# A fourth group of small tables looked up by one-hot matmuls for batch block 1, block 0's events placed anew, the MLP's middle products in column tiles and the last up products in four row tiles

## The diff under test

Group 3 is now made of four of the 1250-row tables (fields 0, 1, 6, 13). For block 1 alone it is looked up by one-hot, in ten chunks instead of eight, and its 16 gathers are left out there; in the other blocks it is gathered as before. All lookups for block 1 are placed in rounds 3 to 23 of block 0, with four chunks of each on ScalarE and the others on VectorE. The turns of block 0 and the preparation of the first lookups are re-ordered, and the cold ids and their table offsets come in one DMA. Each middle product of the MLP (128x128) is issued as four column tiles of 32. For the last block the up products are done in four row tiles of 32 rows by 128 samples, fed by one VectorE instruction (gamma and beta with the context) instead of ScalarE's four, and their relus are shared by ScalarE and VectorE; the out product waits for each half by itself.

```diff
+WIDE = (0, 1, 6, 13)
+WIDE_GROUP = HOT_GROUPS
+WIDE_TABLE_ROWS = 1250
+WIDE_CHUNKS = 10
+WIDE_BLOCKS = (1,)
 HOT_P = HOT_TABLE_ROWS // CHUNKS
 PARTS = 3
-ORDER = HOT + tuple(f for f in range(FIELDS) if f not in HOT)
+SMALL = HOT + WIDE
+ORDER = SMALL + tuple(f for f in range(FIELDS) if f not in SMALL)
...
-ACT_CHUNKS = 6
-DVE_CHUNKS = CHUNKS - ACT_CHUNKS
-BITE_UNITS = CHUNKS * PARTS
+DOUBLE = HOT_GROUPS + 1
+def chunks(k):
+    return WIDE_CHUNKS if k == WIDE_GROUP else CHUNKS
+def act_chunks(b, k):
+    if b == 1:
+        return 4
+    return 8 if k == WIDE_GROUP else 6
...
-BITES_FIRST = {**spread_out(0, 8, (6, 3, 3, 3, 3, 6)), **spread_out(1, 17, (15, 9)), **spread_out(2, 23, (9, 3, 3, 3, 3, 3))}
+def at_rounds(ahead, k, places, first=0):
+    return [(i, (ahead, k, first + n)) for n, i in enumerate(places)]
+BITES_FIRST = {**spread_out(0, 3, (3, 3, 3, 3, 6, 6)), **spread_out(1, 9, (3, 3, 3, 6, 9)),
+               **spread_out(2, 14, (3, 6, 6, 9)), **spread_out(WIDE_GROUP, 18, (3, 6, 3, 6, 6, 6))}
 BITES_LATER = {**spread_out(0, 7, (2, 2, 2, 2, 3, 2, 2, 2, 2, 3, 2)), **spread_out(1, 32, (2, 2, 3, 2, 3, 2, 3, 2, 3, 2)),
                **spread_out(2, 42, (2, 2, 3, 2, 3, 2, 3, 2, 3, 2))}
-AHEAD = {47: (2, 0, 0), 49: (2, 0, 1), 51: (2, 0, 2)}
-SQUARES_FIRST = {**{at: (1, 0, c) for c, at in enumerate((0, 2, 4, 6, 8, 10))},
-                 **{at: (1, 1, c) for c, at in enumerate((11, 12, 13, 14, 15, 16))},
-                 **{at: (1, 2, c) for c, at in enumerate((17, 19, 20, 21, 23, 24))}, **AHEAD}
-SQUARES_LATER = {**{at: (1, 0, c) for c, at in zip((3, 4, 5), (6, 8, 10))},
-                 **{at: (1, 1, c) for c, at in enumerate((12, 14, 16, 23, 25, 27))},
-                 **{at: (1, 2, c) for c, at in enumerate((35, 37, 39, 41, 43, 45))}, **AHEAD}
-EQUALS_FIRST = {4: (1, 0, 6), 6: (1, 0, 7), 14: (1, 1, 6), 16: (1, 1, 7), 21: (1, 2, 6), 22: (1, 2, 7)}
-EQUALS_LATER = {6: (1, 0, 6), 8: (1, 0, 7), 18: (1, 1, 6), 20: (1, 1, 7), 42: (1, 2, 6), 44: (1, 2, 7)}
-TURNS_FIRST = {FIRST_ROUND[g] - 1: g for g in range(HOT_GROUPS, GROUPS)}
+SQUARES_AHEAD = at_rounds(2, 0, (47, 49, 51))
+SQUARES_FIRST = (at_rounds(1, 0, (0, 1, 2, 3)) + at_rounds(1, 1, (4, 6, 8, 9)) + at_rounds(1, 2, (10, 11, 13, 14)) +
+                 at_rounds(1, WIDE_GROUP, (15, 16, 17, 18)) + SQUARES_AHEAD)
+SQUARES_LATER = (at_rounds(1, 0, (6, 8, 10), 3) + at_rounds(1, 1, (12, 14, 16, 23, 25, 27)) +
+                 at_rounds(1, 2, (35, 37, 39, 41, 43, 45)) + SQUARES_AHEAD)
+EQUALS_FIRST = (at_rounds(1, 0, (1, 2, 3, 5), 4) + at_rounds(1, 1, (8, 9, 10, 11), 4) +
+                at_rounds(1, 2, (13, 13, 14, 15), 4) + at_rounds(1, WIDE_GROUP, (16, 17, 18, 18, 20, 21), 4))
+EQUALS_LATER = at_rounds(1, 0, (8, 10), 6) + at_rounds(1, 1, (18, 20), 6) + at_rounds(1, 2, (42, 44), 6)
+TURNS_FIRST = {0: 3, 6: 4, 11: 5, 17: 6, 23: 7, 32: 8, 41: 9}
 TURNS_LATER = {FIRST_ROUND[g] - 3: g for g in range(HOT_GROUPS, GROUPS)}
+WIDE_SPLIT_AFTER = {"high": 9, "rest": 11, "middle": 12, "low": 14}
...
 def turns(b):
-    return TURNS_LATER if b else TURNS_FIRST
+    places = TURNS_LATER if b else TURNS_FIRST
+    return {i: g for i, g in places.items() if not (g == WIDE_GROUP and b in WIDE_BLOCKS)}
 def bites(b):
-    return {} if b + 1 == BLOCKS else BITES_LATER if b else BITES_FIRST
...
+LOOKUPS = [(0, k) for k in range(HOT_GROUPS)] + [(b + 1, bites(b)[i][0]) for b in range(BLOCKS) for i in sorted(bites(b))
+                                                 if bites(b)[i][1] == 0]
+LOOKUP_NO = {what: q for q, what in enumerate(LOOKUPS)}
+FIRST_CHUNK = [sum(chunks(k) for _, k in LOOKUPS[:q]) for q in range(len(LOOKUPS) + 1)]
+GATHERED_GROUPS = [[g for g in range(HOT_GROUPS, GROUPS) if (b, g) not in LOOKUP_NO] for b in range(BLOCKS)]
+GATHERS = [(b, g) for b in range(BLOCKS) for g in GATHERED_GROUPS[b]]
+GATHER_NO = {what: n for n, what in enumerate(GATHERS)}
+SAME_BEFORE = {(b, g): (max(n for n in range(b) if (n, g) in GATHER_NO), g) for b, g in GATHERS if b}
...
+            sp.dma_start(selector[:, :, :], select).then_inc(select_in, 16)
+            sp.dma_start(vectors_sb[:, :], vectors).then_inc(vectors_in, 16)
...
             load_weights(3)
+            load_hot_tables(WIDE_GROUP)
             load_dense(2)
             load_weights(4)
-            sp.dma_start(w1_sb[:, :], w1).then_inc(mlp_weights_in, 16)
+            for q in range(QUADS):
+                sp.dma_start(w1_sb[C * q:C * (q + 1), :], w1).then_inc(mlp_weights_in, 16)
             sp.dma_start(w2_sb[:, :, :], w2.rearrange("(m p) n -> p m n", p=P)).then_inc(mlp_weights_in, 16)
+            sp.dma_start(last_context_sb[:, :], last_context).then_inc(last_context_in, 16)
...
-            for b in range(BLOCKS):
-                if b == 1:
-                    pool.wait_ge(later_rows, 1)
-                for g in range(COLD_GROUPS):
-                    if b:
-                        pool.wait_ge(cold_windows, COLD_GROUPS * (b - 1) + g + 1)
-                    for t in range(TURNS):
-                        pool.indirect_dma_start(
-                            x_rows[:, g, t, :], None, cold_rows[:, :],
-                            bass.IndirectOffsetOnAxis(ap=rows_sb[:, b, g, t:t + 1], axis=0)
-                        ).then_inc(gathered[g], 16)
+            pool.tensor_tensor(rows_sb[:, 0, :, :], rows_sb[:, 0, :, :], first_rows, ALU.add).then_inc(first_rows_ready, 1)
+            pool.wait_ge(first_rows_ready, 1)
+            for b, g in GATHERS:
+                if b and g == GATHERED_GROUPS[1][0]:
+                    pool.wait_ge(later_rows_ready, 1)
+                if (b, g) in SAME_BEFORE:
+                    pool.wait_ge(cold_windows, GATHER_NO[SAME_BEFORE[b, g]] + 1)
+                for t in range(TURNS):
+                    pool.indirect_dma_start(
+                        x_rows[:, g - HOT_GROUPS, t, :], None, cold_rows[:, :],
+                        bass.IndirectOffsetOnAxis(ap=rows_sb[:, b, g - HOT_GROUPS, t:t + 1], axis=0)
+                    ).then_inc(gathered[g - HOT_GROUPS], 16)
...
+            def last_mlp():
+                b = BLOCKS - 1
+                square_centered(b)
+                take_root(b)
+                act.wait_ge(last_ups, 1)
+                for c in range(M1):
+                    act.activation(a1[:, c, 0:2 * LN].rearrange("p (q b) -> p q b", q=2),
+                                   t_ps[:, 0, :, c * LN:(c + 1) * LN], ACT.Relu, bias=const("b1", c)).then_inc(a1_ready, 1)
+                for m in range(M2):
+                    middle_relu(b, m, t_ps[:, 2, m, :])
+                store_out(b)
...
+            act.dma_start(ids_sb[:, 0:2, :, :], ids[:, 0:2, :, :]).then_inc(first_cold_ids_in, 16)
+            act.dma_start(first_ids[:, :], hot_ids[0:len(HOT), 0:BS]).then_inc(first_ids_in, 16)
...
+                    if b == 0 and i == WIDE_SPLIT_AFTER["rest"]:
+                        split_rest(WIDE_GROUP)
+                    if b == 0 and i == WIDE_SPLIT_AFTER["low"]:
+                        split_low(WIDE_GROUP)
...
             norm(BLOCKS - 1)
+            dve.wait_ge(normed, BLOCKS)
+            dve.wait_ge(last_context_in, 16)
+            dve.scalar_tensor_tensor(last_z[:, :], normed_sb[:, :], const("gamma"), last_context_sb[:, :], ALU.mult, ALU.add
+                                     ).then_inc(last_z_ready, 1)
+            dve.wait_ge(last_ups, 1)
+            for c in range(M1):
+                dve.tensor_scalar(a1[:, c, 2 * LN:4 * LN].rearrange("p (q b) -> p q b", q=2),
+                                  t_ps[:, 1, :, c * LN:(c + 1) * LN], const("b1", c), 0.0, ALU.add, ALU.max
+                                  ).then_inc(last_a1_ready, 1)
...
                 for unit in range(first, end):
                     c, part = divmod(unit, PARTS)
                     if part == 0:
-                        if b and c < ACT_CHUNKS:
+                        if b and c < act_chunks(b, k):
                             pe.wait_ge(act_hot, act_hot_count(q, c))
                         else:
                             pe.wait_ge(dve_hot, dve_hot_count(q, c))
                     for f in range(GROUP):
-                        last = pe.matmul(misc_ps[f * E:(f + 1) * E, :], hot_parts[:, GROUP * k + f, c, part, :],
-                                         one_hot[0:HOT_P, c, f, :], start=(unit == 0), stop=(unit == BITE_UNITS - 1))
+                        last = pe.matmul(misc_ps[f * E:(f + 1) * E, :], table_chunk(k, f, c, part),
+                                         one_hot[0:HOT_P, (FIRST_CHUNK[q] + c) % CHUNKS, f, :], start=(unit == 0),
+                                         stop=(unit == PARTS * chunks(k) - 1))
                     if part == PARTS - 1:
...
+            def middle(b, m, c, into):
+                for j in range(P // QUAD):
+                    last = pe.matmul(into[QUAD * j:QUAD * (j + 1), :], w2_sb[:, c, m * P + QUAD * j:m * P + QUAD * (j + 1)],
+                                     a1[:, c, :], start=(c == 0), stop=(c == M1 - 1))
```

(126 more changed lines are left out.)

252 lines of the change are left out of this document (126 added, 126 removed).

## The program it belongs to

```python
# ids: (2048, 40); tables: (rows, 32); W: (780, 32, 32); dense_w: (780, 16)
e = jnp.stack([tbl_f[ids[:, f]] for f in range(40)], axis=1)
t = jnp.einsum('bpe,pef->bpf', e[:, idx_i, :], W)       # all pairs i < j
p = jnp.einsum('bpf,bpf->bp', t, e[:, idx_j, :])
h = p @ dense_w + dense_b
z = (h - mean(h)) * rsqrt(var(h) + 1e-3) * gamma + beta
x = concatenate([z, dense_ctx], axis=1)                  # 16 + 16
x = maximum(x @ W_top1 + b_top1, 0)                      # 32 -> 512
x = maximum(x @ W_top2 + b_top2, 0)                      # 512 -> 256
y = x @ W_top3                                           # 256 -> 1
```

## The kernel as it stood

| | us |
|---|---|
| median of 3 runs (range) | 649.04 (648.26 to 654.22) |
| the profiled execution: its own time / its span | 653.95 / 652.2 |
| TensorE busy (matmul) | 614.2, 94% |
| VectorE busy | 544.3, 83% |
| GpSimd busy (448 indirect gathers) | 430.5, 66% |
| ScalarE busy | 259.5, 40% |
| share of the chain that ended last | PE 58%, POOL 29%, issue 9% |

### Profiler output for the unedited kernel

How to read it: one execution, slowest core, us unless ns; L and a number is a source line. 1 busy time by engine, 2 the same in 40 slices (tenths; PEclk the granted TensorE clock), 3 DMA queues, 4 the chain that set the end, 5 groups by cost and what they waited for, 6 DMA issues and landing times.

```text
span 652.2 us, 10996 instructions
## 1 busy us (share of the span) xinstructions
PE 614.2 (94%) x4676; PEld 176.0 (27%) x4676; DVE 544.3 (83%) x512; ACT 259.5 (40%) x189; POOL 430.5 (66%) x453
## 2 busy tenths in 40 slices
PE   2899889989999997999999999999999999999968
PEld 0422222222222221222322222222222232222222
DVE  2979778889999995589989999789989997799930
ACT  4477399560004933416762954525701001000022
POOL 5777777777777777777777777777777777710000
PEclk9979999999999998999999999999999999999978
DMA  5295001210000002020110002000000000000000
GB/s 147 75 256 155 15 15 46 46 14 15 13 14 14 15 14 48 15 45 15 21 38 15 14 15 48 14 14 14 15 14 14 14 14 15 14 4 1 1 1 0
DMA packets 23697, 20.85 MB, mean 32 GB/s; under 512 B 8264, under 2 KB 22756, under 8 KB 23648
## 3 DMA queue, kind: packets, MB, share of 16 engines
q0 software_dynamic: 14336, 7.37, 7.6%
q1 hardware_dynamic: 8312, 12.17, 6.8%
q10 hardware_dynamic: 1000, 0.60, 0.4%
HBM read 20.05 MB, written 0.06 MB: 31 GB/s over the span
## 4 chain that ended last, share of the span: by engine, by line
PE 58%; POOL 29%; issue 9%; DMA 1%; DVE 1%; ACT 1%; ACTq 0%; DVEq 0%; POOLq 0%
POOL x_rows L380 28%; PE t_ps L654 25%; PE h_ps L667 20%; PE misc_ps L638 4%; PE misc_ps L704 4%; PE t_ps L704 1%; PE t_ps L693 1%; DVE products L551 1%; PE misc_ps L712 1%; PE misc_ps L693 1%; DMA x_rows<-in_cold_rows,rows_sb 1%; DMA bases_sb<-in_bases 1%; ACT z_cat L451 0%; DVE sq_sb L562 0%; PE misc_ps L683 0%
## 5 line engine op out<-in xcount | busy, mean ns | idle before, releaser
L551 DVE TENSOR_TENSOR products<-t_ps,windows 128x1024 f32<-128x1024 f32 (+1 forms) x424 | 488.9, 1206 | 62.2 <-PE t_ps L654 59.5
L380 POOL DMA_INDIRECT x_rows<-in_cold_rows,rows_sb x448 | 429.9, 960 | 136.5 <-issue 135.9
L654 PE MATMUL t_ps<-windows,w_sb 32*128 32x512 f32 x1680 | 294.9, 648 | 13.0 <-DVE products L551 6.1
L667 PE MATMUL h_ps<-products,dw_sb 128*16 128x512 f32 x1680 | 226.1, 606 | 0.0
L654 PEld LDWEIGHTS t_ps<-windows,w_sb 32*128 32x128 f32 x1680 | 96.8, 186 | 166.9 <-issue 93.1
L418 ACT ACTIVATE one_hot<-hot_ids_h,vectors_sb 125x2048 bf16<-125x2048 f16 x54 | 107.4, 1989 | 12.4 <-PE misc_ps L638 12.3
L423 ACT ACTIVATE one_hot<-one_hot 125x2048 bf16<-125x2048 bf16 x54 | 103.1, 1910 | 1.6
L638 PE MATMUL misc_ps<-one_hot,hot_parts 125*32 125x512 bf16 x1152 | 80.4, 386 | 5.4 <-ACT one_hot L423 2.6
L667 PEld LDWEIGHTS h_ps<-products,dw_sb 128*16 128x16 f32 x1680 | 27.9, 95 | 163.9 <-issue 104.8
L638 PEld LDWEIGHTS misc_ps<-one_hot,hot_parts 125*32 125x32 bf16 x1152 | 33.3, 98 | 70.1 <-issue 49.0
L436 ACT ACTIVATE h_sb<-h_ps,vectors_sb 128x512 f32<-128x512 f32 x4 | 2.7, 687 | 110.2 <-PE h_ps L667 110.2
(11 more groups left out here) (34 smaller groups left out, 76.8 us busy)
## 6 DMA issues: line engine op xcount, KB each, us to landing
x_rows<-in_cold_rows,rows_sb POOLq DMA_INDIRECT x448, 2.4
hot_ids_h<-hot_ids_dram SPq DMA_DIRECT2D x9, 512.0 KB, 5.0
products<-in_tbl SPq DMA_DIRECT2D x12, 125.0 KB
w_sb<-in_w_rows SPq DMA_DIRECT2D x1, 960.0 KB, 15.4
dw_sb<-in_dw SPq DMA_DIRECT2D x4, 228.0 KB, 11.1
w_sb<-in_w_rows SPq DMA_DIRECT2D x1, 896.0 KB, 12.2
w_sb<-in_w_rows SPq DMA_DIRECT2D x1, 704.0 KB, 9.2
dw_sb<-in_dw SPq DMA_DIRECT2D x4, 168.0 KB, 8.7
```

Of the source, the lines that this page charges most:

```text
L380: pool.indirect_dma_start(x_rows[:, g, t, :], None, cold_rows[:, :], bass.IndirectOffsetOnAxis(ap=rows_sb[:, b, g, t:t + 1], axis=0)).then ...
L551: dve.tensor_tensor(products[:, m % RING, at, :], t_ps[:, m % SLOTS, at, :], factor, ALU.mult).then_inc(multiplied, 1)
L654: last = pe.matmul(t_ps[:, m % SLOTS, s % 2, :], w_sb[s * E:(s + 1) * E, i * P:(i + 1) * P], window(b, ROUNDS[i][s][0])[s * E:(s + 1) * E, ...
L667: last = pe.matmul(h_ps[QUAD * s:QUAD * s + D, :], dw_sb[:, UNITS_BEFORE[i] + at, :], products[:, m % RING, s % 2, :], start=(i == 0), sto ...
```

## A guess before measuring

The prediction took GpSimd's gathers as the bound up to 250 us, then TensorE and VectorE, and a serial MLP at the end. Its sum was 649 - 8 + 1 - 5 - 2 = 635 us, range 627 to 645.

## Timing with the edit

Run time went down by 3.3%.

| | before | after |
|---|---|---|
| median of the runs, us | 650.88 (4 runs, 648.26 to 654.22) | 629.21 (4 runs, 628.05 to 631.07) |
| ratio, 95% interval | | 0.9667 (0.961 to 0.9724) |
| span of the profiled execution, us | 652.2 | 627.3 |
| TensorE / VectorE busy, us | 614.2 / 544.3 | 602.8 / 556.5 |
| indirect gathers | 448 | 432 |

A forecast was written before the change was run, and what follows sets the result against it.

The forecast's parts named there:

- the added lookup: Block 0, rounds 3 to 23: 120 matmuls and twelve comparisons, mostly hidden by waits for gathers, cost 0 to 3 us, counted 1.
- the forecast 8 us: Block 1, group 7: 16 fewer gathers remove the 4.94 us wait and the clock dip behind it (3 us), 8 together.
- The end gives 5 us: Last MLP: middles begin about 6 us earlier, but more passes run at half clock; net with split out product 5 us.
- Column tiles in the middles give 2 us: Middle products in the other blocks: 24 products, each 0.1 us less with column tiles, 2 us.
- The strongest way to the other side: Block 0: four lookups in the first 24 rounds delay it 15 us or more beyond GpSimd's slack; 657 us; slower 0.04.

## Afterwards

### Why the prediction was right, and where its terms were not

The prediction was 635 us, with a range of 627 to 645, from a median of 649; measured were 629.21 us, beside 650.88 for the kernel before. Direction and range held. The forecast fall was 14 us and the measured one 21.7, and the parts were shared out wrongly. That the time fell in the range is in part luck: the added lookup cost about 8 us instead of 1, and that was covered by the new placing of block 0's work (11 us of block 0), which had no term in the sum. A good part of the forecast 8 us came from an earlier first gather, which had none either.

**The main cause.** About half of the gain is the MLP, not the lookup. With the last block's MLP put back alone the kernel took 638.3 us in place of 629.2, and its stretch from the copy of h to the end 27.4 us in place of 20.0. With each middle product issued as one 128x128 matmul again, and nothing else changed, it took 634.4 us. That is 7.4 us and 4.5 us by the stages, 12 of the 24.9 us between the two profiles. The other half comes from one limit, the gathers of GpSimd that must land before block 1's round 24. It was relieved by a first gather 2.8 us earlier, worth 5 us by itself, and by 16 gathers fewer, worth about 5 us, but only together with the new placing of block 0's work.

The runs can be put in a row, each with one thing more, by their spans:

| kernel | span, us | step | median, us | first round begins, us |
|---|---|---|---|---|
| before | 652.2 | | 650.88 | 36.9 |
| with only an earlier first gather | 646.0 | -6.2 | 647.84 | 38.4 |
| with the MLP's changes too, group 3 gathered, old placing | 633.4 | -12.6 | 635.3 | 39.5 |
| new placing too | 632.8 | -0.6 | 634.27 | 39.1 |
| group 3 looked up for block 1 too (the changed kernel) | 627.3 | -5.5 | 629.21 | 37.0 |

The last column is no part of the gains: it differed by 2.2 us between three profiles with the same program up to there. Counted from the first round the steps are -7.7, -13.7, -0.2 and -3.4 us; by the medians they are -3.0 (-5.1 beside the kernel before on the same chip), -12.5, -1.0 and -5.1. (The third kernel also has the changed order of the first lookups' preparation; no run has it alone, and no profile shows an earlier first round for it.)

Point by point:

- *The wait for group 7 in block 1 and the clock dip behind it vanish, 8 us.* The wait and the dip did vanish, and block 1 went from 153.1 to 142.2 us, 1.6 of it by the column tiles as in blocks 2 and 3. (The 4.94 us that the prediction calls the wait are the flight of the last gather from its issue; VectorE idled 6.33 us. In the granted clock by slices of the kernel before the dip is an 8 in the 16th, 244.6 to 260.9 us.) With group 3 gathered again in the changed kernel waits of 6.65 us for group 6 and 0.69 for group 7 came back in block 1, with gathers issued for nobody waits of 2.35 and 1.80; the mechanism is shown. But the 8 us are not all due to the swap (the lookup of group 3 for block 1 in place of its 16 gathers). The prediction missed that the table offsets come with the ids in one DMA, so that the first gather goes out at 3.85 us instead of 6.63: the kernel before with only its first loads re-ordered, so that the first gather went out at 4.08 us, had no wait at that transpose any more and took 647.8 us beside 653.0. It missed, too, that the last gather's flight was long, 4.94 us beside a median of 2.4, while a load of 512 KB of ids was in flight with it (DMA share 0.97 from 252 to 254 us); with the earlier first gather this load came only after the landing, and the flight took 2.4 us. No run moves that load alone, so that it was the cause is not shown.
- *The added lookup costs 1 us, because block 0 waits for gathers now and then.* Too small; it is about 8 us. With neither lookup nor gathers for group 3 in block 1 (its window holds zeros, so that part of the result is left out) the time was 621.0 us in place of 629.2, and block 0 took 145.3 us from its first round to its end instead of 153.0. From 65 to 105 us the chain of waits runs through ScalarE's one-hot rows, so the slack that I read as TensorE's idle time was not there for all engines. That block 0 nevertheless ended 3.8 us sooner than before is the work of the new placing, to which the prediction gave nothing: with the old placing and the same swap block 0 ended at 204.2 us instead of 190.0, 10.4 of the 14.1 us being longer work and the rest a later first round.
- *The end gives 5 us, as earlier middles would run more passes at half clock.* Mis-sized: it was 7.0 us in the profiles, 7.4 when undone alone. The step that failed is the clock. The middles began 6.0 us sooner behind the copy of h, just as predicted (7.0 instead of 13.0 us), and from their start to the end it took 13.0 us instead of 14.1. The prediction took 1 us or more off those 6 for more passes at half clock, but there were no more of them. Of the middles' passes about five ran at the slow pace of 0.86 us in both kernels (638.14 to 642.42 before, 614.28 to 618.37 after), since the clock rose 6.9 us after the first up product instead of 11.4. Windows of the end, before and after (clock third from last):

```profile
640.00:642.00 2.00, 2.00 (x4) 0.96 (x3) 0.00 (x0) 0.00 (x0) 0.00 (x0) 0.50 0.00 0
642.00:644.00 2.00, 2.00 (x5) 0.81 (x5) 0.00 (x0) 0.00 (x0) 0.00 (x0) 0.93 0.00 0
```

```profile
616.00:618.00 2.00, 2.00 (x16) 0.64 (x12) 0.00 (x0) 0.00 (x0) 0.00 (x0) 0.50 0.00 0
618.00:620.00 2.00, 2.00 (x20) 0.54 (x16) 0.00 (x0) 0.09 (x1) 0.00 (x0) 0.95 0.00 0
```

  Both begin at 1.2 GHz (0.50) and go to 2.4 within the middles. Why the second rose sooner no run here tells. The half clock of the end lasted 13.7 us in all three profiles with the old last MLP, and 3.4 to 10.2 us in seven with the new one (6.8 in the changed kernel), whose last MLP took 18.4 to 20.9 us, so the 7.0 is uncertain by about 1.5 us.
- *Column tiles in the middles give 2 us.* Mis-sized: 24 rounds with a middle product went from 3.11 to 2.91 us, 4.8 us together, and undoing them gave 4.5 by the stages. The prediction took 0.1 us for each; it is 0.1 at the switch from the contraction and nearly 0.1 at the switch back. The Trainium skill, in "TensorE: Matmul & The Clock Gate", section "LDWEIGHTS (loading the stationary operand)", says that a weight load's time follows the number of its columns. The trace agrees in direction but not in proportion: the mean load of the 128-column middle was 193 ns and that of a 32-column one 110 ns. That these loads are what the switches cost is not shown.
- *The strongest way to the other side: the lookups delay block 0 by more than GpSimd's slack gives back, 657 us.* It did not come, but it is real: with the lookups in their old rounds the same swap made the kernel 6.5 us slower in span (633.4 to 639.9) and 5.5 by the medians, with the new ones 5.5 us faster (632.8 to 627.3) and 5.1 by the medians. And the new placing alone was worth 0.6 us, as block 0's 11 us went into the wait for the gathers in block 1. Each is worth something only with the other.

Left open are why the first round begins up to 4 us later in one profile than in another, which moves the whole kernel, and why the kernel before took 648.3 to 649.0 us in some runs and over 651 in most: with the earlier first gather all twelve runs took 646.6 to 648.7, so the wait in block 1 may be what differs, but no profile of a shorter run was kept.

### What to carry to other kernels

Where an engine feeds another in a fixed order (here gathers at one per 1.25 us), its first issue counts beside its number of issues: look at what holds the first one, and at what else is in flight when the last one lands, before taking work away. Judge a swap of work between engines together with its place: against a gather limit an earlier block only waits longer, and without that limit a delay of the block is paid in full (block 0 ended 14.1 us later with the old placing, and the kernel 12.6). In a stream of matmuls of unlike tile shapes, count the switches between shapes, and try an occasional 128x128 product in the column tiles of its neighbours (0.2 us a round here). Set single profiles side by side from a common event, such as the first round, and not from zero.

### What the runs showed of the hardware

- A short idle stretch of TensorE costs twice. Before the transposed group arrived TensorE idled for 4.7 us, and then ran at half clock for 6.8 us; windows of the kernel before (PE busy first, clock third from last):

```profile
254.00:256.00 2.00, 0.00 (x0) 0.00 (x0) 0.58 (x1) 0.00 (x0) 1.50 (x2) 1.00 0.38 84
256.00:258.00 2.00, 0.71 (x2) 0.50 (x4) 2.00 (x3) 0.00 (x0) 1.39 (x3) 0.64 0.08 13
258.00:260.00 2.00, 2.00 (x8) 0.15 (x8) 2.00 (x3) 0.00 (x0) 1.70 (x2) 0.50 0.14 16
```

- At the same full clock, four column tiles of 32 run back to back at the pace of one 128x128 matmul (0.43 us a pass in the last MLP of either kernel), so the tiles cost nothing there, though they are four times the instructions.
- The same up products took 2.09 us at half clock as 32 matmuls over 128 samples in four row tiles, and 7.19 us as 8 matmuls over 512 samples on 32 rows, also at half clock.
- The same last gather of a group landed 4.94 us after its issue while 512 KB of ids were being loaded, and 2.4 us after it in the kernel where that load came later; no run moves the load alone.
